# Last node stage: the last bias on GpSimd, the last normalization on ScalarE, rings of three

**Profiler page.** One profiled execution on the slowest core, in us unless ns is written; L12 is line 12 of the kernel. 1 busy time (PEld: TensorE's weight loads), 2 busy tenths in 40 slices (PEclk: granted clock), 3 DMA queues, 4 the chain that ended last, 5 costly groups with the idle time before them and its releaser, 6 DMA issues. The chain is left out here.

```text
span 8913.2 us, 298275 instructions
## 1 busy us (share of the span) xinstructions
PE 6936.4 (78%) x76462; PEld 5933.8 (67%) x77340; DVE 6273.4 (70%) x22076; ACT 3972.3 (45%) x11793; POOL 6109.8 (69%) x6618
## 2 busy tenths in 40 slices
PE   2666666666777777776678888999999999999966
PEld 2555555555666666664257777888888888888854
DVE  4444444444444444446978888999999999999977
ACT  0322322333333333332045555666666666666644
POOL 2777777777777777774267777777777777777600
PEclk6555555555555555555689999999999999999978
DMA  6333333333333333334455666666666666666622
GB/s 191 81 75 74 75 75 75 76 76 76 76 76 77 77 77 78 78 78 98 145 159 169 173 172 172 174 175 176 176 177 179 179 180 180 180 181 180 170 66 59
DMA packets 1219915, 1116.67 MB, mean 125 GB/s; under 512 B 488326, under 2 KB 1054614, under 8 KB 1219084
## 3 DMA queue, kind: packets, MB, share of 16 engines
q0 software_dynamic: 266640, 701.22, 28.6%
q1 hardware_dynamic: 910334, 399.11, 16.5%
q10 hardware_dynamic: 42878, 15.64, 0.7%
HBM read 924.92 MB, written 190.19 MB: 125 GB/s over the span
## 5 line engine op out<-in xcount | busy, mean ns | idle before, releaser
L588 POOL DMA_INDIRECT g_rows<-table,g_index x3136 | 2978.0, 950 | 958.5 <-issue 882.9
L588 POOL DMA_INDIRECT e_rows<-kv_table,e_index x3136 | 2974.5, 949 | 953.4 <-issue 923.2
L675 PE MATMUL g_p_sum<-g_wgt,g_hot_f 128*128 128x136 f32 x7040 | 1918.7, 454 | 105.7 <-DVE g_wgt L759 22.4
L675 PEld LDWEIGHTS g_p_sum<-g_wgt,g_hot_f 128*128 128x128 f32 x7040 | 1637.4, 330 | 336.6 <-DVE g_wgt L759 274.6
L648 ACT CAST g_hot_f<-g_hot 128x512 f32<-128x512 bf16 x880 | 543.8, 618 | 2618.8 <-DVE g_hot L639 2616.3
L656 PE MATMUL g_p_hot<-k_ident_b,g_hot 128*128 128x128 bf16 x3520 | 534.6, 307 | 1158.2 <-DVE g_hot L639 1157.4
L656 PEld LDWEIGHTS g_p_hot<-k_ident_b,g_hot 128*128 128x128 bf16 x3520 | 302.6, 130 | 1232.7 <-DVE g_hot L639 1231.8
L734 DVE TENSOR_TENSOR g_score<-g_rows,g_p_tgt 128x32 f32<-128x32 f32 x880 | 165.8, 188 | 1254.1 <-POOLq L81 853.3
L1250 PE MATMUL e_p_sum<-e_wgt,e_hot_f 128*128 128x136 f32 x7040 | 1013.0, 287 | 2.3 <-DVE e_wgt L1180 2.3
L742 DVE SCALAR_TENSOR_TENSOR g_acc<-g_acc,g_unit,g_p_sum 128x136 f32<-128x136 f32 x880 | 313.0, 356 | 857.1 <-PE g_p_sum L675 836.5
L1250 PEld LDWEIGHTS e_p_sum<-e_wgt,e_hot_f 128*128 128x128 f32 x7040 | 881.5, 191 | 2.6 <-issue 2.6
(11 more groups left out here) (204 smaller groups left out, 14352.4 us busy)
## 6 DMA issues: line engine op xcount, KB each, us to landing
e_attr<-in_attr_t SPq DMA_DIRECT2D x880, 128.0 KB
e_qblk<-q_table SPq DMA_DIRECT2D x880, 96.0 KB
agg<-g_acc SPq DMA_DIRECT2D x880, 68.0 KB
agg<-e_acc SPq DMA_DIRECT2D x880, 68.0 KB
g_rows<-table,g_index POOLq DMA_INDIRECT x3136
e_rows<-kv_table,e_index POOLq DMA_INDIRECT x3136
g_cols<-in_dst_cols SPq DMA_DIRECT2D x880, 2.0 KB
g_tblk<-tgt SPq DMA_DIRECT2D x880, 6.0 KB
```

The costliest lines, as they stand in the source:

```text
L588: nc.gpsimd.indirect_dma_start(out=self.rows[:, (slot + 1) % RING, t, :], out_offset=None, in_=self.table, in_offset=bass.IndirectOffsetOn ...
L675: last = nc.tensor.matmul(u.p_sum[p % banks][:, :, :].rearrange("p h c -> p (h c)"), u.hot_f[:, p, t, :], u.wgt[:, p, t, :, :].rearrange(" ...
```

**Starting point.**

| what | value |
|---|---|
| time, median of 3 | 8906.17 us (8901.54 to 8907.07) |
| profiled execution, its time and its span | 8914.82 us, 8913.2 us |
| `finish`, in the trace | from about 8500 us to the end |
| 8600 to 8700 us: TensorE, VectorE, ScalarE busy; granted clock | 69.72, 81.22, 47.52 us; 0.80 |
| 8700 to 8800 us: the same | 65.83, 85.54, 47.99 us; 0.88 |
| starts of p_o (line 1492) at 8747.54 and 8758.13 us, each 2.94 us long, granted clock 1.00 | 10.59 us apart |
| square root z_std, 128x9, mean of one | 303 ns |
| table loads on ScalarE, in each step one before the square root, one before the Gelu | 1283 ns each |

**Reference program.**

```python
conv = agg.reshape(n, D) + x @ Wskip + bskip
h = _ln(conv + x, g1, b1)
ffn = jax.nn.gelu(h @ Wf1 + bf1, approximate=False) @ Wf2 + bf2
y = _ln(ffn + h, g2, b2)                   # what the second layer returns
return _layernorm(x + y, axis=-1)
```

**Change tried.** The addition `xb = x1 + b2` goes from VectorE to GpSimd, two steps ahead of its use. The last normalization `res = (y3 - mean) * rstd` goes from VectorE to ScalarE as `y3 * rstd + shift`, where VectorE computes `shift = -mean * rstd` (128x3) after its reciprocal; on ScalarE it stands at the end of a step, behind ht. `xb` and `y3` become rings of three, and the waits follow. ScalarE's loop begins three steps later.

```diff
--- before.py
+++ after.py
@@ -1328,6 +1328,7 @@
 def finish(nc, st, k, agg1, node1, out):
 
 
+
     agg = st.sb("z_agg", [P, NBLK, NBLK, H, HC])
     skip = st.sb("z_skip", [P, NBLK, NBLK, D])
     x1 = st.sb("z_x1", [P, NBLK, NBLK, D])
@@ -1341,8 +1342,8 @@
     act1 = st.sb("z_act1", [P, FF // P, NBLK * P])
     y2 = st.sb("z_y2", [P, NBLK, D])
     t2 = st.sb("z_t2", [P, NBLK, D])
-    xb = st.sb("z_xb", [P, NBLK, D])
-    y3 = st.sb("z_y3", [P, NBLK, D])
+    xb = st.sb("z_xb", [P, NBLK, NBLK, D])
+    y3 = st.sb("z_y3", [P, NBLK, NBLK, D])
     res = st.sb("z_res", [P, NBLK, NBLK, D])
     b1f2 = st.sb("z_b1f2", [P, D])
     less_bf2 = st.sb("z_less_bf2", [P, 1])
@@ -1350,6 +1351,7 @@
     mv = st.sb("z_mv", [P, 3 * NBLK, 2])
     std = st.sb("z_std", [P, 3 * NBLK])
     rstd = st.sb("z_rstd", [P, 3 * NBLK])
+    shift = st.sb("z_shift", [P, NBLK])
     p_t = st.ps("z_p_t", [P, NBLK * P])
     p_f = [st.ps(f"z_p_f{i}", [P, NBLK * P]) for i in range(FF // P)]
     p_o = [st.ps(f"z_p_o{i}", [P, NBLK, D]) for i in range(NBLK)]
@@ -1362,7 +1364,7 @@
     y2_done, t2_done, xb_done, y3_done, res_done = (st.sem("z_" + n) for n in ("y2_done", "t2_done", "xb_done", "y3_done", "res_done"))
     stats1_done, stats2_done, stats3_done, mv_done, std_done, rstd_done = (
         st.sem("z_" + n) for n in ("stats1_done", "stats2_done", "stats3_done", "mv_done", "std_done", "rstd_done"))
-    passed, ready = st.sem("z_passed"), st.sem("z_ready")
+    shift_done, passed, ready = st.sem("z_shift_done"), st.sem("z_passed"), st.sem("z_ready")
     steps = BLOCKS // NBLK
     halves = node1.rearrange("(s b p) (a c) -> a s p b c", b=NBLK, p=P, a=2)
 
@@ -1416,14 +1418,11 @@
                 if has(s, 2, steps):
                     dve.wait_ge(loaded_a[n], laps(j, n, NBLK, 32))
                     nc.vector.tensor_scalar(den[:, :, :], agg[:, n, :, :, C], 1e-30, None, ALU.max).then_inc(den_done, 1)
-                if has(s, 0, steps):
-                    dve.wait_ge(loaded_x[p], laps(s, p, NBLK, 16))
-                    nc.vector.tensor_tensor(xb[:, :, :], x1[:, p, :, :], k.b2[:, :].unsqueeze(1).to_broadcast([P, NBLK, D]), ALU.add).then_inc(xb_done, 1)
                 if has(s, 2, steps):
                     dve.wait_ge(den_done, j + 1)
                     nc.vector.reciprocal(rec[:, :, :], den[:, :, :]).then_inc(rec_done, 1)
                 if has(s, -1, steps):
-                    moments(y3, 2, s, stats3_done).then_inc(mv_done, 1)
+                    moments(y3[:, n, :, :], 2, s, stats3_done).then_inc(mv_done, 1)
                 if has(s, 2, steps):
                     dve.wait_ge(rec_done, j + 1)
                     nc.vector.tensor_tensor(conv[:, :, :].rearrange("p b (h c) -> p b h c", h=H), agg[:, n, :, :, 0:C],
@@ -1452,26 +1451,24 @@
                 dve.wait_ge(std_done, turn)
                 nc.vector.reciprocal(rstd[:, :], std[:, :]).then_inc(rstd_done, 1)
                 dve.wait_ge(rstd_done, turn)
+                if has(s, -1, steps):
+                    if has(s, -2, steps):
+                        dve.wait_ge(res_done, s - 1)
+                    nc.vector.scalar_tensor_tensor(out=shift[:, :], in0=mv[:, 2 * NBLK:, 0], scalar=-1.0, in1=rstd[:, 2 * NBLK:],
+                                                   op0=ALU.mult, op1=ALU.mult).then_inc(shift_done, 1)
                 if has(s, 2, steps):
                     dve.wait_ge(t1_done, j + 1)
                     for b in range(NBLK):
                         last = nc.vector.scalar_tensor_tensor(out=hb[:, n, b, :], in0=t1[:, b, :], scalar=rstd[:, b:b + 1], in1=b1f2[:, :],
                                                               op0=ALU.mult, op1=ALU.add)
                     last.then_inc(hb_done, 1)
-                if has(s, -1, steps):
-                    if has(s, -1 - NBLK, steps):
-                        dve.wait_ge(stored[n], laps(s - 1 - NBLK, n, NBLK, 16))
-                    for b in range(NBLK):
-                        last = nc.vector.tensor_scalar(res[:, n, b, :], y3[:, b, :], mv[:, 2 * NBLK + b, 0:1], rstd[:, 2 * NBLK + b:2 * NBLK + b + 1],
-                                                       ALU.subtract, ALU.mult)
-                    last.then_inc(res_done, 1)
                 if has(s, 0, steps):
                     dve.wait_ge(t2_done, s + 1)
                     dve.wait_ge(xb_done, s + 1)
-                    if has(s, -1, steps):
-                        dve.wait_ge(res_done, s)
+                    if has(s, -NBLK, steps):
+                        dve.wait_ge(res_done, s - NBLK + 1)
                     for b in range(NBLK):
-                        last = nc.vector.scalar_tensor_tensor(out=y3[:, b, :], in0=t2[:, b, :], scalar=rstd[:, NBLK + b:NBLK + b + 1], in1=xb[:, b, :],
+                        last = nc.vector.scalar_tensor_tensor(out=y3[:, p, b, :], in0=t2[:, b, :], scalar=rstd[:, NBLK + b:NBLK + b + 1], in1=xb[:, p, b, :],
                                                               op0=ALU.mult, op1=ALU.add)
                     last.then_inc(y3_done, 1)
                     dve.wait_ge(y3_done, s + 1)
@@ -1526,16 +1523,32 @@
                     if has(s, 1, steps):
                         act.wait_ge(f_mm, 4 * s + 8)
                     nc.scalar.activation(ht[:, :], p_t[:, :], ACT.Identity, bias=less_bf2[:, 0:1]).then_inc(ht_done, 1)
-
-            staggered(act, 2, 1, step, steps, NBLK)
+                if has(s, -1, steps):
+                    n = (p - 1) % NBLK
+                    if has(s, -1 - NBLK, steps):
+                        act.wait_ge(stored[n], laps(s - 1 - NBLK, n, NBLK, 16))
+                    act.wait_ge(shift_done, s)
+                    for b in range(NBLK):
+                        last = nc.scalar.activation(res[:, n, b, :], y3[:, n, b, :], ACT.Identity,
+                                                    bias=shift[:, b:b + 1], scale=rstd[:, 2 * NBLK + b:2 * NBLK + b + 1])
+                    last.then_inc(res_done, 1)
+
+            staggered(act, 2, 1, step, steps, NBLK, 2 * NBLK)
 
         @block.gpsimd
         def _(pool):
-            def step(j, p):
-                pool.wait_ge(res_done, j + 1)
-                pool.dma_start(step_rows(out, j), res[:, p, :, :]).then_inc(stored[p], 16)
-
-            over_ring(pool, steps, NBLK, step)
+            def step(s, p):
+                n, o = (p + 2) % NBLK, (p - 1) % NBLK
+                if has(s, 2, steps):
+                    pool.wait_ge(loaded_x[n], laps(s + 2, n, NBLK, 16))
+                    if has(s, -1, steps):
+                        pool.wait_ge(y3_done, s)
+                    nc.gpsimd.tensor_tensor(xb[:, n, :, :], x1[:, n, :, :], k.b2[:, :].unsqueeze(1).to_broadcast([P, NBLK, D]), ALU.add).then_inc(xb_done, 1)
+                if has(s, -1, steps):
+                    pool.wait_ge(res_done, s)
+                    pool.dma_start(step_rows(out, s - 1), res[:, o, :, :]).then_inc(stored[o], 16)
+
+            staggered(pool, 2, 1, step, steps, NBLK)
             for p in range(NBLK):
                 pool.wait_ge(stored[p], laps(steps - NBLK + p, p, NBLK, 16))
```

**Effect.** Run time stayed within half a per cent, up by 0.43%.

The changed kernel takes 8941.98 us (median of 6, 8936.40 to 8961.04) against 8904.53 us of the kernel before, a ratio of 1.0043 with a 95% interval of 1.0032 to 1.0054: slower by 37 us. I had predicted 8901 us and a range up to 8924. The profiled execution is the slowest of the six (8961.04 us), so its trace shows 46 us more than the trace of before, and not 37.

What follows compares the result with a forecast made beforehand. It took the last stage's round through p_o, y2, square root and Gelu, mostly not VectorE, to bound a step; 3 to 5 us gained and 5 us lost sum close to zero, giving 8901 us, likely 8860 to 8924.

Steps and rivals of the forecast that it cites:

- the change acts only in the last stage: Whole kernel: only the last stage is affected, some 410 us of the span, in 33 steps of about 11.7 us.
- the sum at zero: Last stage: 3 to 5 us gained in full-clock steps against 5 us lost on ScalarE, sum close to zero.
- The round of the last stage: Last-stage step: p_o, y2, moments, square root, Gelu, p_o bound it; VectorE work is off it except in few full-clock steps.
- ScalarE's three activations: Last stage, between z_ht and the next square root: 0.95 us together against 0.63 us idle, about 0.3 us lost per slow step.
- the milder steps: Last-stage steps less slow than the one read: the three added ScalarE activations lose nothing there.
- hidden on GpSimd: Last stage: the GpSimd addition runs two steps ahead of its use and is hidden.
- The way I named for the other side: Last stage: activations lengthen the pause, p_o is slow in every step, 8930 us; chance 0.18 of slower by over 0.2%.
- My link from the pause to the clock: Last stage: the clock falls after the Gelu's pause of some 3 us, and p_o pays up to 2.5 us.
- The 40 us that I thought possible: Last stage: with VectorE off the round, short steps of about 9.9 us may follow at full clock, 40 us less.

**Why the prediction was wrong.**

**The main cause.** The kernel is slower by 37 us because GpSimd now executes a two-input addition at all. Once it does, the indirect gathers that GpSimd issues in the two edge stages take 9 and 11 ns more in the median (944 and 946 ns before, 953 and 957 after), the gathers set the pace of these stages, and there are 6272 of them: in the profiles the last stage begins 51.8 us later. It is shown from both sides. The old kernel with a single GpSimd addition of 0.45 us behind its last store, and nothing else changed but the small tile that it writes, took 8952.1 us against 8909.1 (ratio 1.0049, 1.0032 to 1.0065), with gathers of 952 and 953 ns. The changed kernel with the addition back on VectorE took 8898.7 us against 8909.1 (0.9988, 0.9978 to 0.9997).

**The step that failed: "the change acts only in the last stage".** I took it that instructions act where they stand, read the waits of that stage alone and put the sum at zero. The stage did about that: from its first load to its last normalization it lasts 389.8 us where it lasted 395.6. I had no term for the 8500 us ahead of it, and no row of the trace of before could have given one, since no two-input operation of GpSimd is in it.

**What kind of coupling it is.** Neither longer code nor GpSimd's work in the last stage: with a GpSimd copy in the place of the addition, in every step and on the same tiles (the last bias is then left out of the result), the time was 8897.4 us against 8909.1 and the gathers were at 944 and 946 ns. Not every new operation: with one multiplication by a constant in place of the one addition the ratio was 0.9998 (0.9989 to 1.0008) and the gathers were at 947 and 949 ns. That series ran 13 to 20 us above the others, the kernel before included, and what raised it was not tested, so a smaller effect of the multiplication is not excluded. Whether another two-input operation does what the addition does was not run. And not the mere presence of the addition: under a branch that is never taken it cost nothing (1.0000, 0.9990 to 1.0010), with the branch turned round 45 us (1.0049, 1.0033 to 1.0066). In that last run the addition is GpSimd's last arithmetic of the execution, behind all gathers, which are slow all the same, from the first on (952 ns in the median of the first 82 too). From this I infer that an executed addition leaves something behind that lasts into later executions of the program. This is argued and not shown: no run looked at the first execution after a load, and the first one listed of either run with the single addition is already slow (8946.26 and 8962.97 us). What an executed addition would leave, the trace doesn't show, and it stays open.

**The round of the last stage: seen again, but hardly tested.** I had said that the addition y2 on VectorE waits for the second product p_o on TensorE, and that work taken from VectorE is therefore off the round that bounds a step. After the change y2 still waits for p_o: 1.44 us in a slow step, 23.4 us in 340 us of the stage, where it was 26.5. But VectorE was hardly relieved. It lost 1.4 us of its own work in a step, and nearly as much came back, since its operations beside the GpSimd addition stretch and the shift was added: in 340 us it is busy 278.9 us before and 279.8 after. From these sums, over some 29 steps before and 30 after, I estimate that it does 0.3 us less in a step, not 1.2. What a real relief of VectorE is worth, this change doesn't show.

**ScalarE's three activations: mis-sized.** I had estimated 0.95 us from a larger and a tiny activation; they take 1.25 us (482 ns each, overlapped), and the square root's table load then follows without a pause, where ScalarE had waited 0.63 us before. In a slow step of after, that load starts 2.07 us after y2 does, 1.85 in one of before: 0.2 us lost, where I had put 0.3. For the milder steps I had put nothing, but there too most of ScalarE's pause is gone: VectorE's means kept that load waiting 30.1 us in 340 us before, 7.7 after. It didn't decide the stage, which is shorter all the same.

**The GpSimd addition: hidden on GpSimd, not for VectorE.** It takes 1.0 us, two steps ahead of its use, and nobody waits for it; but VectorE's operations beside it stretch. The three of t2, the first step of the second normalization, take 0.87 us together without it; with the addition beside them they took 2.18 us, and the group's mean rose from 346 to 608 ns. The group that does the same for the first normalization rose from 348 to 463. With a one-input GpSimd copy in the place of the addition t2's mean was 504 ns, with the addition back on VectorE 345. The Trainium skill, in "GPSIMD Engine Reference", section "Specifications", says that GpSimd shares its SBUF interfaces with VectorE and that they contend where a VectorE instruction has two SBUF inputs; this trace agrees, the stretched operations have two. The same page, section "Elementwise — side-by-side cycle accounting", gives a GpSimd addition 1.96 times VectorE's time at 2048 elements; here, at 384, it is 1004 ns against 553, 1.8 times.

**The way I named for the other side: not this.** I had 8930 us for the case that the activations lengthen TensorE's pause before p_o and p_o turns slow in every step. The measured time lies near it by luck. The pause did lengthen, in 340 us of the stage from 89.5 us over some 29 of p_o to 105.1 over some 30, but p_o turned faster: the mean of one of its matmuls fell from 375 to 339 ns, and the granted clock of the stretch rose from 0.83 to 0.90. My link from the pause to the clock wasn't borne out by the trace of before either: there p_o took 5.48 us after a pause of 3.14 us, and 2.94 us after one of 3.80. What decides it stays open.

**The gain that was lost.** With the addition back on VectorE, the rest of the change is 10 us faster than the kernel before (8898.7 us against 8909.1). Of the last stage alone I can't say more: in five profiles whose last stage is the old one it lasted 387.9 to 399.9 us, in the three with the normalization on ScalarE 377.5, 382.2 and 389.8, the longest of them the one with the addition on GpSimd. How much of the gain is VectorE's relief and how much the faster p_o was not separated. The 40 us that I thought possible from short steps at full granted clock didn't come.

**What to carry to other kernels.**

Where GpSimd's gathers set the pace of a kernel, a GpSimd instruction of a kind that the kernel didn't execute before has to be priced against all of them, and not only where it stands: here one addition of 0.45 us cost 43 us. Before a move of elementwise work to GpSimd is judged, compare the median of the gathers in the two traces; here the two-input addition slowed them, a copy left them alone, and a multiplication by a constant showed no loss against the kernel before of its series. And compare the starts of the stages first: the time was lost ahead of the first changed instruction.

**What the runs showed of the hardware that was not expected.**

- A two-input addition on GpSimd, executed once as its last arithmetic, goes with gathers of 952 to 954 ns in the whole execution, against 944 to 946; the same program with the addition skipped has 944 and 946.
- It is the gathers that change: with the one addition at the end, GpSimd's index copies take 223 and 221 ns in the mean (224 and 220 before), and the issue of its plain transfers of node and kv_table 756 and 752 ns, as before.
- The gathers also wander by some 3 ns without an executed addition: such profiles have medians of 944 and 946 or of 947 and 949, and the kernel before had medians from 8904.5 to 8924.1 us in four series. A comparison across series would have blurred a loss of 0.4%.
